# A state-space layer between two feed-forward layers: the decay sums from split step sizes

**Trace summary.** The page is one execution under the profiler, slowest core; times in us unless marked ns, Lnnn a source line. Parts: engine busy times, 40 slices in busy tenths (PEclk is TensorE's granted clock), DMA queues, the critical chain, the costliest instruction groups (busy, mean ns, idle before and its releaser), DMA issues.

```text
span 681.1 us, 11396 instructions
## 1 busy us (share of the span) xinstructions
PE 632.8 (93%) x3754; PEld 530.1 (78%) x3754; DVE 497.8 (73%) x1410; ACT 318.9 (47%) x577; POOL 290.5 (43%) x236
## 2 busy tenths in 40 slices
PE   0897999999999998999999999979979999999997
PEld 0686888988998876677676776848869889889887
DVE  3799966868977458687786878896698676578552
ACT  3554433524535535665565655545355335335222
POOL 1278774455542543333433244330153643644532
PEclk9998999999999998999999999999989999999999
DMA  9200100000000000000000000000000000000000
GB/s 338 93 1 2 44 27 1 1 1 1 0 1 1 1 1 0 1 1 1 0 0 0 0 0 0 0 1 0 1 1 1 11 21 0 31 0 0 31 1 31
DMA packets 6967, 11.11 MB, mean 16 GB/s; under 512 B 1040, under 2 KB 5904, under 8 KB 6544
## 3 DMA queue, kind: packets, MB, share of 16 engines
q1 hardware_dynamic: 6928, 10.63, 4.4%
HBM read 8.53 MB, written 2.10 MB: 16 GB/s over the span
## 4 chain that ended last, share of the span: by engine, by line
PE 63%; DVE 25%; issue 7%; ACT 2%; SPq 1%; POOL 1%; DVEq 0%; POOLq 0%; ACTq 0%
PE bank L1494 40%; PE bank L1640 17%; DVE work L820 6%; PE bank L1500 4%; DVE work L494 2%; DVE x L907 1%; DVE work L862 1%; DVE work L612 1%; DVE workr L723 1%; DVE work L865 1%; PE bank L1796 1%; SPq L368 1%; DVE work L803 1%; DVE equal L596 1%; DVE stats L505 1%
## 5 line engine op out<-in xcount | busy, mean ns | idle before, releaser
L1354 POOL TENSOR_TENSOR workr<-work,workr 128x512 fp32r<-128x512 f32 x64 | 94.1, 1471 | 171.4 <-ACT workr L1041 171.3
L1640 PEld LDWEIGHTS bank<-wd,workr 128*128 128x128 f32 x768 | 100.6, 192 | 5.5 <-POOL workr L1354 0.7
L1640 PE MATMUL bank<-wd,workr 128*128 128x256 f32 x768 | 103.1, 284 | 0.0
L1494 PE MATMUL bank<-workr,wg 128*128 128x512 f32 (+1 forms) x384 | 100.0, 395 | 2.7 <-DVE work L612 2.6
L1494 PE MATMUL bank<-workr,wu 128*128 128x512 f32 (+1 forms) x384 | 97.5, 389 | 0.0
L612 DVE SCALAR_TENSOR_TENSOR work<-work,bank 128x512 f32<-128x512 f32 x64 | 43.8, 684 | 63.5 <-PE bank L1494 28.1
L1041 ACT ACTIVATE workr<-work 128x512 fp32r<-128x512 f32 x64 | 40.3, 630 | 96.8 <-PE bank L1640 62.5
L1500 PE MATMUL bank<-cst,work 128*128 128x128 f32 (+1 forms) x368 | 58.2, 283 | 29.2 <-DVE work L494 20.3
L1494 PEld LDWEIGHTS bank<-workr,wu 128*128 128x128 f32 x384 | 72.1, 188 | 15.3
L1494 PEld LDWEIGHTS bank<-workr,wg 128*128 128x128 f32 x384 | 68.2, 189 | 15.2 <-DVE work L612 3.4
L1500 PEld LDWEIGHTS bank<-cst,work 128*128 128x128 f32 (+1 forms) x368 | 43.6, 146 | 45.1 <-issue 33.1
(11 more groups left out here) (157 smaller groups left out, 1129.4 us busy)
## 6 DMA issues: line engine op xcount, KB each, us to landing
x<-in_u SPq DMA_DIRECT2D x4, 512.0 KB, 6.8
out<-x SPq DMA_DIRECT2D x3, 512.0 KB, 3.0
work<-in_wg SPq DMA_DIRECT2D x1, 1024.0 KB, 6.0
staged<-in_wu SPq DMA_DIRECT2D x1, 1024.0 KB, 8.1
staged<-in_wd SPq DMA_DIRECT2D x1, 1024.0 KB, 11.8
work<-in_win SPq DMA_DIRECT2D x1, 640.0 KB, 3.8
work<-in_de SPq DMA_DIRECT2D x1, 512.0 KB, 10.7
work<-in_ue SPq DMA_DIRECT2D x1, 512.0 KB, 11.4
```

The costliest lines, as they stand in the source:

```text
L1354: gp.tensor_tensor(gus[:, LO, n % 2, :], gu[:, n % 2, :], gus[:, HI, n % 2, :].bitcast(fp32), ALU.subtract)\
L1494: last = nc.tensor.matmul(out, lhsT, rhs, start=n == 0, stop=n == len(pairs) - 1)
L1640: last = nc.tensor.matmul(o, lhsT, rhs, start=u % NU == 0 and m == 0 and g % 2 == 0, stop=u == NU - 1 and m == 2, skip_group_check=True)
```

**Timings so far.**

| | before |
|---|---|
| median of 3 runs | 681.7 us (680.91 to 682.96) |
| profiled execution, its own time | 682.93 us |
| its span | 681.1 us |
| mean granted TensorE clock | 0.989 |
| PE (TensorE) busy | 632.8 us, 93% |
| DVE (VectorE) busy | 497.8 us, 73% |
| ACT (ScalarE) busy | 318.9 us, 47% |
| POOL (GpSimd) busy | 290.5 us, 43% |
| state-space part | about 235 to 465 us of the span |
| in 350 to 380 us: PE, DVE, ACT, POOL busy | 28.93, 23.73, 18.24, 10.85 us of 30 |
| the next of two neighbouring groups in the chain of waits | 28.85 us later (DVE L878 at 353.63 and 382.48) |

**Computes.**

```python
xBC = silu(conv(xBC))                          # 4 taps, per channel
dt = softplus(dt + dt_bias)                    # step sizes, 8 heads
A = -exp(A_log);  a = A * dt
Lmat = exp(segsum(a))                          # [h, l, s] = exp(sum of a over s < t <= l), 0 above the diagonal
Y_diag = einsum('bhcls,bcshp->bhclp', (C @ B.T) * Lmat, x * dt)
Y_off  = C @ state_before * exp(cumsum(a))
y = Y_diag + Y_off + D * x
y = rmsnorm(y * silu(z)) @ W_out.T
```

**Modification.** The step sizes `a` are split by VectorE into `a_hi`, rounded to float32r, and `a_lo`, the rest. GpSimd makes two triangle tiles per scanned tile, one of each part, each in two operations of 512 columns, so four operations in place of one of 1024. TensorE adds the two products in PSUM, both operands in float32r, in place of one float32 product. `tri_after` is copied to float32r once. GpSimd signals once, after the fourth operation.

```diff
+        tri_after_r = workr[:, adiag_at + NH * P:adiag_at + NH * P + P]
-        adiag = [nc.alloc_sbuf_tensor_at(f"adiag{g}", [P, NH * P], fp32, offset=base + 4 * at)
+        adiag = [nc.alloc_sbuf_tensor_at(f"adiag{g}", [P, NH * P], f32r, offset=base + 4 * at)
...
+        adiag_lo = nc.alloc_sbuf_tensor_at("adiag_lo", [P, NH * P], f32r, offset=base - 4 * WORK["work"] + 4 * tail_at)
+        adiags = [[adiag[0][:, 512 * n:512 * (n + 1)] for n in range(2)], [adiag[1][:, 512 * n:512 * (n + 1)] for n in range(2)]]
+        adiags_lo = [[adiag_lo[:, 512 * n:512 * (n + 1)] for n in range(2)], [gus[:, n, 1, :] for n in range(2)]]
...
+                    v.tensor_copy(tri_after_r, tri_after).then_inc(S["tri"], 1)
...
                 v.tensor_tensor(a[:, q, :, :], dt[:, q, :, :], negA[:, :].unsqueeze(1).to_broadcast([P, AG, NH]), ALU.mult)\
                     .then_inc(S["a"], 1)
+                dve.wait_ge(S["a"], nth(f + 1))
+                v.tensor_copy(a_hi[:, q, :, :].bitcast(f32r), a[:, q, :, :]).then_inc(S["a_hi"], 1)
+                dve.wait_ge(S["a_hi"], nth(f + 1))
+                v.tensor_tensor(a_lo[:, q, :, :], a[:, q, :, :], a_hi[:, q, :, :], ALU.subtract).then_inc(S["a_lo"], 1)
...
-            def scan_in(b, q, tiles=range(AG)):
+            def scan_in(b, q, tiles=range(AG), early=False):
-                pool.wait_ge(S["a"], nth(b + 1))
+                pool.wait_ge(S["a_lo"], nth(b + 1))
+                if early:
+                    pool.wait_ge(w_lo["v"], 2)
                 for g in tiles:
                     pool.wait_ge(S["segps"], nth(2 * (b * AG + g - 1)))
                     if g == 1:
                         pool.wait_ge(S["yg"], nth(b * AG))
-                    gp.tensor_tensor(adiag[g][:, :].rearrange("p (h l) -> p h l", h=NH),
-                                     tri_incl.unsqueeze(1).to_broadcast([P, NH, P]),
-                                     a[:, q, g, :].unsqueeze(2).to_broadcast([P, NH, P]), ALU.mult).then_inc(S["ad"], 1)
+                    for part_of, parts in ((a_hi, adiags), (a_lo, adiags_lo)):
+                        for n in range(2):
+                            last = gp.tensor_tensor(parts[g][n].rearrange("p (h l) -> p h l", h=NH // 2),
+                                                    tri_incl.unsqueeze(1).to_broadcast([P, NH // 2, P]),
+                                                    part_of[:, q, g, NH // 2 * n:NH // 2 * (n + 1)].unsqueeze(2)
+                                                    .to_broadcast([P, NH // 2, P]), ALU.mult)
+                    last.then_inc(S["ad"], 1)
...
             def decay_sums(k, g, early=False):
+                if early:
+                    pe.wait_ge(S["tri"], nth(1))
                 pe.wait_ge(S["ad"], nth(k))
...
                 for n in range(2):
-                    mm(bank[DECAY_BANK[early] + n][:, :], [(tri_after, adiag[g][:, 512 * n:512 * (n + 1)])]).then_inc(S["segps"], 1)
+                    mm(bank[DECAY_BANK[early] + n][:, :], [(tri_after_r, h[g][n]) for h in (adiags, adiags_lo)]).then_inc(S["segps"], 1)
```

More of the change, by code:

```diff
@@ L169, in program @@
         adiag_at = used["att", "workr"]
-        assert adiag_at + NH * P <= pairs_at and NH * P == 2 * NEXP
-        adiag = [nc.alloc_sbuf_tensor_at(f"adiag{g}", [P, NH * P], fp32, offset=base + 4 * at)
+        assert adiag_at + NH * P + P <= pairs_at and NH * P == 2 * NEXP
+        tri_after_r = workr[:, adiag_at + NH * P:adiag_at + NH * P + P]
+        adiag = [nc.alloc_sbuf_tensor_at(f"adiag{g}", [P, NH * P], f32r, offset=base + 4 * at)
                  for g, at in enumerate((pairs_at, adiag_at))]
@@ L182, in program @@
         a = part("att", 2, AG, NH)
+        a_hi = part("att", 2, AG, NH)
+        a_lo = part("att", 2, AG, NH)
         decays = part("att", 2, 3, AG, NH)
@@ L201, in program @@
         Z.append(part("att", AG, DI))
+        tail_at = used["att", "work"]
+        part("att", NH * P)
+        adiag_lo = nc.alloc_sbuf_tensor_at("adiag_lo", [P, NH * P], f32r, offset=base - 4 * WORK["work"] + 4 * tail_at)
+        adiags = [[adiag[0][:, 512 * n:512 * (n + 1)] for n in range(2)], [adiag[1][:, 512 * n:512 * (n + 1)] for n in range(2)]]
+        adiags_lo = [[adiag_lo[:, 512 * n:512 * (n + 1)] for n in range(2)], [gus[:, n, 1, :] for n in range(2)]]
         state = sb("state", [NS, DI])
@@ L246, in program @@
             "act": ("h", "back", "u", "xc", "eu", "decays", "lx", "tz", "xt", "bt", "ss", "yt", "o", "zc"),
-            "dve": ("xn", "conv", "raw", "ab", "a", "cbm", "m", "yoff", "yadd", "state", "yg", "x1", "hl"),
+            "dve": ("xn", "conv", "tri", "raw", "ab", "a", "a_hi", "a_lo", "cbm", "m", "yoff", "yadd", "state", "yg", "x1", "hl"),
             "pool": ("ad", "xdt", "xdd", "dec")}
@@ L1432, in front_late @@
                     pool.wait_ge(ffn_s[0]["w"], nth(BLOCKS))
-                    scan_in(0, 0, (0,))
+                    scan_in(0, 0, (0,), True)
             S = att_s
-            def scan_in(b, q, tiles=range(AG)):
-                pool.wait_ge(S["a"], nth(b + 1))
+            def scan_in(b, q, tiles=range(AG), early=False):
+                pool.wait_ge(S["a_lo"], nth(b + 1))
+                if early:
+                    pool.wait_ge(w_lo["v"], 2)
                 for g in tiles:
```

**Effect.** The kernel now needs 0.75% more time.

The changed kernel takes 685.9 us (median of 8 runs, 683.35 to 687.41) against 681.26 us (8 runs) before: ratio 1.0075, 95% interval 1.0052 to 1.0098. It is slower by 4.6 us.

The account below looks back on a forecast made before the run. In each group a chain of waits was taken to bound the kernel, about 17 us through VectorE, then about 11 through TensorE. 2.7 us (step sizes) plus 1.6 (slips, scan entry) over 681.7 gave 686 us, 682 to 692 in 8 of 10.

Parts of the forecast that it names:

- That TensorE's saving does not reach the end: Decay products: 0.94 us less TensorE time per tile, 15 us in all, little reaching the end because TensorE waits for others.
- The rival that TensorE really leads: State-space part: half of the 15 us reaches the end against 2.7 us of VectorE, 677 us; faster by over 0.3%: 0.14.
- Two step-size operations, 0.38 us per group on the chain: Behind the step sizes: two dependent VectorE operations of about 0.19 us delay the convolution in 7 groups, 2.7 us.
- Some groups slip by 0.1 to 0.5 us because GpSimd's slack is used up: In the groups: GpSimd's four operations use all slack, so some groups slip; with the scan's entry this adds 1.6 us.
- GpSimd's times: Triangles in a group: start at 354.4 us, four operations of about 1.05, tile 0 ends at 358.6, tile 1 at 362.8.
- the product's lateness: Tile 0's decay product ends at 359.7 us, just ahead of the 360.0 at which TensorE is released.
- VectorE's stretching: In the groups: the longer GpSimd work can stretch VectorE's work; no separate size given.
- The entry to the scan adds part of 1.6 us: At the scan's entry tile 1's triangles also come before `inputs`; together with the group slips this adds 1.6 us.
- 2.7 plus 1.6 us: Whole kernel: 2.7 us for the step-size operations plus 1.6 for group slips and scan entry, over 681.7, gives 686.

Follow-up runs that it names:

- the scalar-tensor-tensor form: VectorE's state-space normalization as scalar-tensor-tensor in place of tensor-scalar: on the changed kernel 683.36 us, ratio 1.0029; on the kernel before, as a control, 680.48 us, ratio 1.0002.

**Why the prediction was right, and where its steps missed.**

The prediction was 686 us (682 to 692), slower; the measured time is 685.9 us against 681.26, 0.75% more (0.52% to 0.98%). Direction and size held. Not all of the steps did.

**The main cause.** GpSimd's triangle work per tile went from one operation of 1.90 us to four of about 1.04, and in each group the second tile's now run while VectorE normalizes the next input. That operation pair went from 0.73 to 2.31 us, and the transposes that open TensorE's part of the group wait for it: 0.72 us per group. With GpSimd's four operations as the only addition (old product, no split) the kernel took 689.15 us, 1.08% more than before, each group 0.75 us longer, the normalization again 2.31 us. With only the low triangles taken out of the changed kernel the normalization took 0.72 us and the one undisturbed group 28.91 us, against 29.64 with them; the whole kernel was 0.35% slower than before (0.01% to 0.69%) and not 0.75%. The three parts of the change, each run alone, add up: 28.85 us per group before, plus 0.41 (VectorE's two operations), minus 0.38 (shorter product), plus 0.75 (GpSimd) makes 29.63; the changed kernel measured 29.64. That holds for the groups. The three totals add less well: no change, no change and 1.08%, against 0.75% for the whole, which their intervals allow.

The Trainium skill, page "SBUF — State Buffer", section "Who interferes with whom", gives a reason: VectorE and GpSimd share a port pair, held for a whole instruction, by GpSimd, by VectorE's tensor-scalar in its two-port modes and, for reads, by VectorE operations with two SBUF inputs. This case agrees: tensor-scalar operations of 128x2 elements took 0.16 us without GpSimd and 1.00 us under its 1.04 us operations. It also fits that the scalar-tensor-tensor form, which has two SBUF inputs, was still stretched (1.66 us in the changed kernel, 0.87 in the kernel before), and that the convolution's operations, which read one input from PSUM, were not (0.48 us in both).

**That TensorE's saving does not reach the end: right in the sum, wrong in how.** The saving was put at 0.94 us per tile, 15 us in all, and its effect at nothing. The decay products of a tile did fall from 1.88 us to 1.08 and 1.20, and TensorE was 8.5 us less busy in all, little more than half of the forecast. Alone the shorter product made undisturbed groups 0.38 us shorter, which was not forecast: GpSimd's scaling of the state starts sooner and leaves VectorE's residual operation alone (0.47 us, not 1.26), but meets the multiplication ahead of it (1.09 us, not 0.69). And the kernel with that alone took 682.23 us, no change (ratio 1.0004, 0.9977 to 1.0031): TensorE then waits 1.6 us per group, and in some groups its granted clock falls behind that wait and the group takes 30.1 us. So the saving turned into idle time. That the idle time brought the clock down is read from the order of events; no run put a wait there and changed nothing else. The rival that TensorE really leads, at 677 us, falls with the 682.23 us.

**Two step-size operations, 0.38 us per group on the chain: right.** Alone they made a group 0.41 us longer. What was missed is that alone they cost nothing in total (680.84 us, ratio 1.000, 0.9976 to 1.0023). In the profiles the end of the scan was 2.48 us shorter with them, because TensorE's clock fell at another place: one fall held GpSimd back, so the normalizations took 1.98 us and not 3.71, and a later fall of the kernel before was absent. Whether that is more than luck stays open. In the changed kernel it is not so: from the last step sizes to the last residual it takes 41.19 us, before 39.45. There GpSimd's work, its triangles first, stretches the chain of small VectorE operations ahead of the normalizations (five of them take 0.82 to 1.97 us where others take 0.17), and these start 14.88 us behind the last step sizes, before 10.62.

**Some groups slip by 0.1 to 0.5 us because GpSimd's slack is used up: the step that failed.** GpSimd's times were forecast well enough (tile 0's triangles ready 5.0 us after the step sizes; they were 5.3 us after, 352.98 to 358.25), and the product's lateness of 1.20 us did no harm, as forecast. But the slip was looked for in who is late for whom. VectorE's stretching was named in half a sentence and not priced; it was the larger term, 0.72 us in every group, and the gain of 0.38 us hid half of it in the sum. The trace before had its price: a residual operation of 1.26 us beside one of 0.47, the first under GpSimd's scaling of the state.

**The entry to the scan adds part of 1.6 us: not seen.** From GpSimd's last operation for the first layer to the second step-size line it takes 59.22 us before (236.37 to 295.59) and 59.29 after (234.12 to 293.41), with falls of the clock inside both.

In the two traces, the five groups from there on add 3.75 us and the rest 1.23 us (1.74 at the end of the scan, less 0.51 behind it), which with 0.07 for the entry makes 5.05 us, against 4.6 between the medians. That 2.7 plus 1.6 us came so near is in part luck: the stretching was priced too low, the gain of 0.38 us per group was left out, and the 1.6 us for slips and the entry stood in the place of 1.74 at the scan's end that nobody looked for.

**What to carry to other kernels.**

When work is added on GpSimd, list VectorE's operations that will run during it, not only who waits for the result: an operation of 0.16 us took 1 us there, and four normalizations at the end of the scan took 1.38, 1.98 or 3.71 us by where GpSimd's work fell. The price can be read ahead from the trace, by looking for one line with two durations and for what GpSimd did in the long one. Time taken off TensorE where it already waits for others bought nothing here, and the granted clock was lower with it.

**What the runs showed of the hardware that was not expected.**

- TensorE's granted clock can be lower behind waits of less than 2 us. In the kernel with only the high triangles it was 0.57 in 397 to 400 us, near the lower of the two levels (1.2 of 2.4 GHz), after a wait of 1.77 us that ended at 394.4, and the group took 1.66 us more; four groups in a row did so. The kernel before waits 0.95 us there, and in 295 to 445 us its clock stays at 1.00. In the changed kernel the idle time is split by the late triangle (1.20, 0.30 and 0.66 us), and in 325 to 445 us the clock stays at 1.00 as well. That the split keeps the clock up was not tried by itself.
- The length of the wait alone doesn't decide. In the same profile the clock stayed at 1.00 behind a wait of 1.76 us, and with VectorE's two operations alone it was 0.50 in 449 to 451 us after waits of only 0.91 and 0.40 us. The kernel with only the high triangles ran from 677.75 to 688.5 us.
- GpSimd can be the one that is stretched. In the changed kernel its first low-triangle operation starts 0.13 us behind VectorE's multiplication by the gate, which has both inputs in SBUF; it took 1.49 us where the same operation takes 1.04, and VectorE's took 0.72.
- Parts that add per group need not add in the total: the same 0.41 us per group ended as no change.
